# Scores of two heads issued as one interleaved group on two row strips, with fewer warming products

### Which function is being tuned?

```python
qkv = x @ w_qkv.T + b_qkv
q, k, v = (layer_norm(dwconv3x3(t, w)) * g + b for each of q, k, v)   # 12 heads, head size 16
attn = einsum('bqc,bkc->bqk', q * scale, k)        # 256 x 256 scores for each head
rel_h = einsum('bhwc,hkc->bhwk', r_q, Rh)
rel_w = einsum('bhwc,wkc->bhwk', r_q, Rw)
attn = softmax(attn + rel_h[..., :, None] + rel_w[..., None, :])
o = attn @ v + q
x = x + o @ w_proj.T + b_proj
```

### What does the change do?

There are four parts. The scores of heads 2p and 2p+1 are issued together, with the products alternating between the two heads and so between two strips of 32 partitions and two banks; the group of heads h+1 and h+2 is issued in the turn of an odd head h, once VectorE has read both banks. The turns of heads 0, 1, 2, 10 and 11 have a warming product; before, those of heads 0, 1, 2, 3, 5, 7, 9 and 11 had one. At the start of the program the seven warming products are spread over more waits (4, then 3, become 4, 1, 1 and 1). GpSimd adds the projection's bias to x after the twelve heads' bias tiles, where it did it before building the constants of the second attention.

```diff
@@ GpSimd
             pool.tensor_scalar(rcbm[:, :], one_of_head, ...)
-            pool.wait_ge(ld["xtok"], 16)
-            pool.wait_ge(ld["rows"], 16)
-            bproj = rows[:, R_BPROJ:R_BPROJ + CH].unsqueeze(1).broadcast_to([128, TT, CH])
-            pool.tensor_tensor(xb[:, :, :], xtok[:, :, :], bproj, ALU.add).then_inc(S["xb_done"], 1)
...
                     pool.tensor_tensor(bias0[:, h % 2, it, :]..., rh, rw, ALU.add).then_inc(S["bias_done"], 1)
+            pool.wait_ge(ld["xtok"], 16)
+            pool.wait_ge(ld["rows"], 16)
+            bproj = rows[:, R_BPROJ:R_BPROJ + CH].unsqueeze(1).broadcast_to([128, TT, CH])
+            pool.tensor_tensor(xb[:, :, :], xtok[:, :, :], bproj, ALU.add).then_inc(S["xb_done"], 1)
@@ TensorE
             keep_warm(4, zeros[:, 0:128], zeros[:, 0:TOK], 7)
+            pe.wait_ge(ld["xT"], 16)
+            keep_warm(1, zeros[:, 0:128], zeros[:, 0:TOK], 7)
             pe.wait_ge(ld["cst0"], 16)
             pe.wait_ge(S["gn_steps"], 2)
             mm(bank[0][0:KC, 0:4], ...).then_inc(S["gn_grp"], 1)
-            keep_warm(3, zeros[:, 0:128], zeros[:, 0:TOK], 7)
+            keep_warm(1, zeros[:, 0:128], zeros[:, 0:TOK], 7)
+            pe.wait_ge(S["gn_log"], 1)
+            keep_warm(1, zeros[:, 0:128], zeros[:, 0:TOK], 7)
...
-            def score0(h):
-                t, r = h // 4, slice(32 * (h % 4), 32 * (h % 4 + 1))
+            def score_pair(p):
+                t = p // 2
                 pe.wait_ge(S["qparts_done"], t + 1)
                 pe.wait_ge(S["klo_done"], t + 1)
-                if h == 1:
+                if p == 0:
                     pe.wait_ge(S["nrm_done"], 4)
-                if h >= 2:
-                    pe.wait_ge(S["nscore_done"], TT * (h - 1))
-                for it in range(TT):
-                    q = qparts[t][r, it * 128:(it + 1) * 128]
-                    dst = halves(SCORE_BANK[h % 2], TOK)[:, it, :]
-                    mm(dst, q, khigh[t][r, :], start=True, stop=False)
-                    last = mm(dst, q, klow[t][r, :], start=False, stop=True)
-                last.then_inc(S["score_done"], 1)
+                else:
+                    pe.wait_ge(S["nscore_done"], TT * 2 * p)
+                for it in range(TT):
+                    for keys in (khigh, klow):
+                        for h in (2 * p, 2 * p + 1):
+                            r = slice(32 * (h % 4), 32 * (h % 4 + 1))
+                            last = mm(halves(SCORE_BANK[h % 2], TOK)[:, it, :], qparts[t][r, it * 128:(it + 1) * 128], keys[t][r, :],
+                                      start=(keys is khigh), stop=(keys is klow))
+                            if it == TT - 1 and keys is klow:
+                                last.then_inc(S["score_done"], 1)
...
-                if h < 3 or h % 2:
+                if h < 3 or h > 9:
                     keep_warm(1, ident, cst0[:, 0:TOK], PT_BANK[h % 2])
...
-            score0(0)
+            score_pair(0)
             variance(4, 4)
...
             for h in range(HEADS0):
-                if h + 1 < HEADS0:
-                    score0(h + 1)
+                if h % 2 and h + 1 < HEADS0:
+                    score_pair((h + 1) // 2)
                 if h >= 2:
                     values0(h - 2)
```

### What did one profiled run look like?

How to read it: one execution, slowest core, us unless ns; L and a number is a source line. 1 busy time by engine, 2 the same in 40 slices (tenths; PEclk the granted TensorE clock), 3 DMA queues, 4 the chain that set the end, 5 groups by cost and what they waited for, 6 DMA issues and landing times.

```text
span 166.8 us, 2896 instructions
## 1 busy us (share of the span) xinstructions
PE 157.2 (94%) x995; PEld 136.0 (81%) x995; DVE 116.1 (70%) x291; ACT 92.1 (55%) x217; POOL 89.0 (53%) x113
## 2 busy tenths in 40 slices
PE   7699999999999978997999999998999999999992
PEld 5378476578787766885998897998899999999992
DVE  0638699698979846596587635385499797976752
ACT  3123607689696882590898635286256675653500
POOL 8499964578386502991556493008926448091000
PEclk9999999999999999999999999999999999999999
DMA  5950042216600000630000270026528748500001
GB/s 157 309 183 0 2 141 62 75 56 154 273 4 0 0 0 0 190 147 0 0 2 4 41 290 0 4 49 284 189 46 285 194 156 271 182 13 0 4 0 47
DMA packets 6404, 15.91 MB, mean 95 GB/s; under 512 B 1358, under 2 KB 3702, under 8 KB 6390
## 3 DMA queue, kind: packets, MB, share of 16 engines
q1 hardware_dynamic: 6102, 15.27, 28.8%
q10 hardware_dynamic: 288, 0.45, 0.8%
HBM read 14.72 MB, written 0.96 MB: 94 GB/s over the span
## 4 chain that ended last, share of the span: by engine, by line
PE 80%; POOL 8%; DMA 3%; DVE 3%; ACT 2%; issue 2%; ACTq 0%; POOLq 0%; DVEq 0%
PE bank L1310 18%; PE bank L1334 11%; PE bank L1335 5%; PE bank L1000 5%; PE bank L968 5%; PE bank L1088 4%; PE bank L1197 4%; POOL wsplit L348 4%; DMA cols<-in_cols 3%; PE bank L1061 3%; PE bank L1076 3%; PE bank L1230 2%; PE bank L1204 2%; POOL tapw L305 2%; PE bank L1024 2%; POOL wsplit L376 2%
## 5 line engine op out<-in xcount | busy, mean ns | idle before, releaser
L348 POOL TENSOR_TENSOR wsplit<-wraw,wsplit 128x768 fp32r<-128x768 f32 (+2 forms) x18 | 35.3, 1983 | 37.0 <-ACT wsplit L423 16.9
L1310 PE MATMUL bank<-xparts,wsplit 128*128 128x256 f32 x240 | 31.0, 285 | 1.0 <-issue 0.9
L1310 PEld LDWEIGHTS bank<-xparts,wsplit 128*128 128x128 f32 x240 | 29.4, 191 | 1.7 <-ACT wsplit L423 1.2
L1334 PE MATMUL bank<-wsplit,parts 128*128 128x384 f32 x96 | 27.7, 358 | 0.0
L423 ACT ACTIVATE wsplit<-wraw 128x1536 fp32r<-128x1536 f32 (+1 forms) x16 | 21.1, 1329 | 9.9 <-PE bank L1335 7.4
L335 POOL TENSOR_TENSOR attn<-relt 128x256 f32<-128x256 f32 x24 | 18.8, 807 | 11.2 <-DVE nmax L738 7.5
L1335 PE MATMUL bank<-wsplit,parts 128*128 128x192 f32 x96 | 24.0, 250 | 0.0
L597 ACT ACTIVATE parts<-bank 128x512 fp32r<-128x512 f32 x24 | 14.3, 598 | 13.6 <-PE bank L1310 13.4
L1335 PEld LDWEIGHTS bank<-wsplit,parts 128*128 128x128 f32 x96 | 18.3, 191 | 0.0
L891 DVE SCALAR_TENSOR_TENSOR parts<-bank,parts 128x512 fp32r<-128x512 f32 x24 | 15.5, 681 | 4.0 <-ACT parts L597 4.0
L1334 PEld LDWEIGHTS bank<-wsplit,parts 128*128 128x128 f32 x96 | 18.1, 188 | 0.0
(11 more groups left out here) (191 smaller groups left out, 304.4 us busy)
## 6 DMA issues: line engine op xcount, KB each, us to landing
wraw<-in_wexp SPq DMA_DIRECT2D x8, 768.0 KB, 4.7
wraw<-in_wexp SPq DMA_DIRECT2D x8, 576.0 KB, 4.8
cst<-in_cst SPq DMA_DIRECT2D x1, 544.0 KB, 7.1
rel_products<-ubuf SPq DMA_DIRECT2D x2, 248.0 KB, 2.0
wqkv<-in_wqkv SPq DMA_DIRECT2D x1, 432.0 KB, 5.5
cst<-in_cst ACTq DMA_DIRECT2D x1, 376.5 KB, 4.3
w1cat<-in_w1cat SPq DMA_DIRECT2D x1, 336.0 KB, 6.3
wqkv<-in_wp SPq DMA_DIRECT2D x3, 96.0 KB
```

The source lines that it names most:

```text
L348: pool.tensor_tensor(w[:, 1, a:b], wraw[0:p, e % 2, a:b], w[:, 0, a:b].bitcast(fp32), ALU.subtract).then_inc(S[done], 1)
L1310: last = mm(halves(UP_BANK[u % 4], TOK)[:, i, :], wt, x[:, :], start=(n == 0), stop=(n == len(terms) - 1))
L1334: mm(y, h_hi[:, e % 2, hh, t], w[:, :, c], start=(hh == 0), stop=False)
```

### What were the times without the change?

| | us |
|---|---|
| median of 3 runs | 168.9 |
| lowest and highest | 167.91, 169.0 |
| the profiled execution | 168.67 |
| its span in the profile | 166.8 |
| TensorE busy in the span | 157.2 (94%) |
| VectorE busy | 116.1 (70%) |
| ScalarE busy | 92.1 (55%) |
| GpSimd busy | 89.0 (53%) |

### Did it help?

New time over old: 0.9908, so faster.

| | us |
|---|---|
| median of 13 runs, kernel before | 168.69 |
| median of 13 runs, kernel after | 167.26 |
| lowest before, lowest after | 167.91, 166.88 |
| ratio after / before | 0.9908, 95% interval 0.9879 to 0.9938 |
| the profiled execution after, and its span | 166.88, 165.1 |

The ratio makes 1.55 us of 168.69, by its interval 1.05 to 2.04 us. The medians of the table differ by 1.43 us, as they are taken over all 13 runs.

A forecast was written before the change was run, and what follows sets the result against it. The prediction took TensorE to set the pace in the first attention (busy 25.13 of 25.21 us), with VectorE's idle time limiting the gain. Only the 2.4 us there counted: 168.9 - 2.4 = 166.5 us, between 165.1 and 168.2.

The forecast's parts named there:

- TensorE would lose 2.3 to 5 us of work: First attention: 1.3 us from three fewer warming products plus 1 to 3.7 us from pairing scores leave TensorE.
- six pairs at 1.34 - 0.7 us: First attention's scores: two heads took 1.34 us, about 0.7 if strips run side by side; six pairs save up to 3.7.
- VectorE would give back less, at most its idle time: First attention (31.56 to 56.77): VectorE, busy 21.69 us with 3.52 us idle, can give back at most 3.5 us.
- 2.4 us would arrive: First attention: of TensorE's 2.3 to 5 us less work, 2.4 us shortens the kernel; everything after moves up.
- a wait of VectorE for the next pair's scores: First attention: next pair starts once both banks are read; meanwhile VectorE has just one subtraction, 0.69 us.
- the likeliest of the three outcomes: Whole kernel: faster by over 1%, chance 0.70, against 0.24 for within 1% and 0.06 for slower by over 1%.
- The start's warming products would be free: Program start: moving the warming products should cost and gain nothing, as the granted clock is 1.00.
- Moving GpSimd's bias addition would be free: GpSimd: the later bias addition should cost nothing, since GpSimd waits 3.7 us for the relative products afterwards.
- The rival, 0.31 us for each change of strip and 172.5 us: Scores: each product costs 0.31 us, a pair 2.5 instead of 1.34; six add 7; about 172.5 us; slower by over 1%: 0.06.

### Why was the prediction right, and which terms were off?

**Main cause.** The change made the kernel 1.55 us faster (ratio 0.9908 of 168.69 us; the medians are 168.69 and 167.26) because the scores of two heads on two strips of 32 partitions are computed side by side: the eight products of two heads take 0.67 us, as long as four of one head did. That the pair carries the gain was shown. With the old warming products put back between the scores and the pair kept, the ratio was 0.9896; with the old warming products put back at the start and the pair kept, it was 0.9912. Both kernels also kept the later bias addition on GpSimd. The fewer warming products alone brought nothing measurable in the time (1.0006). That the pair does it by the overlap, and not by its new place in the order, is read from the traces. No kernel had the pair without the overlap. But TensorE was idle for only 0.14 us of the score stage before (from VectorE's first reading of scores to the end of the last head's low part), so a new order of the same work could have brought little there, and the pair alone took 3.76 us of work off it (27.85 to 24.09).

**TensorE would lose 2.3 to 5 us of work: right, at the upper end.** It lost 5.03 us in the score stage, 3.76 by the pair and 1.27 by the warming products. The upper end was summed a little low, as six pairs at 1.34 - 0.7 us make 3.8 and not 3.7. The prediction left open if the strips would run side by side; they do. The Trainium skill says so in "TensorEngine Tiling (Array Packing)", section "Key Properties": different tiles of the array can load weights and multiply in parallel. The trace agrees, with 0.67 us for eight products.

**VectorE would give back less, at most its idle time: right.** The prediction counted that idle time in a stretch that ended with head 9 and found 3.5 us; to the last head it is 3.69. The stage shrank by 1.81 us, and VectorE's idle time fell by 1.74. That VectorE holds TensorE up afterwards was shown from both sides. With 1.27 us of warming products put back on TensorE the stage changed by 0.04 us. With 3.05 us taken from VectorE (half of each low part left out) it shrank by a further 1.43 us. That is about half, so waits between VectorE, ScalarE and TensorE share the limit.

**2.4 us would arrive: mis-sized.** It was an estimate without a sum behind it, and it came close to the time by allowance and not by working. The term was 1.81 us in the profile and 1.55 in the timed runs, whose interval (1.05 to 2.04 us) holds the 1.81. What the prediction named as the cost, a wait of VectorE for the next pair's scores, was small: its waits for scores inside the stage fell from 3.22 to 0.73 us. What it did not name took part of that back: VectorE's waits for ScalarE's high parts rose from 0.16 to 0.86 us. The change came out 0.92% faster, so the likeliest of the three outcomes, faster by over 1% (0.70), was just missed, and the one within 1% (0.24) came.

The clock may have taken a part in the timed runs as well; the prediction took it as given from its 1.00 before. Six of the 13 runs after the change had a clock of 0.996 or more and took 166.88 to 167.21 us; four had 0.98 to 0.99 and took 167.26 to 168.70. Of the 48 runs of the kernel before that were taken beside the experiments 46 had at least 0.996. The five kernels with the pair, the change itself among them, had less in 29 of 49 runs, the old warming products put back or not. This is a coincidence in the runs and not a shown cause: the kernel before with only the new start had a lower clock in six of twelve runs too, and with only the fewer warming products in three of ten. In an execution of the pair issued head after head the granted clock fell to 0.50 after a stretch with TensorE busy 0.79 of 2 us, and the stage took 26.93 instead of 26.18 us. In the profiled execution after the change TensorE was busy 0.78 of 2 us in the same place and the clock stayed at 1.00. The Trainium skill names a clock gate that follows TensorE's activity, in "TensorE: Matmul & The Clock Gate", section "Part 1: The HAM clock gate". The trace agrees in the first of these two executions, with 0.50 after that stretch, and shows in the second that the stretch alone does not bring it about.

**The start's warming products would be free: missed.** Spread over more waits, alone on the kernel before, they brought a ratio of 0.9959 (0.9919 to 0.9999), about 0.7 us, without making the best run faster. The prediction's reason, a granted clock of 1.00, does not hold for the start: the trace has no record of the clock there, and the first record, of 1.00, began 4.8 us into the span in the profile before but 10.3 and 10.6 us into it in two other executions with the same start. In those two the second group of warming products took 2.91 us instead of 1.54. With the new start the record began at 4.8 to 6.3 us in all five profiles. The runs of before at a clock of 0.996 and more spread over 168.29 to 170.84 us, those with only the new start over 168.39 to 168.97. With six such runs on the one side the gain is the least certain number here, and the other six of that kernel took 172.86 us and more at a clock of 0.97 or less.

**Moving GpSimd's bias addition would be free.** After the change it runs at 51.91 us, for 1.00 us, and is done 8 us before VectorE uses its result at 60.94. It was not tried alone.

**The rival, 0.31 us for each change of strip and 172.5 us: fell.** Eight products with seven changes of strip take 0.67 us, not 2.5. (By its own terms the rival's time would be 168.9 + 7 - 1.3 = 174.6 us; the 2.1 us of slack that led to 172.5 were not worked out.)

### What carries over to other kernels?

Products with a short contraction are worth issuing in groups on different strips of partitions. Before counting the gain, add up the busy time of the next engine over the exact same stretch: its idle time is the most that can come back, and here half of it did. An engine made faster than its neighbours waits. Here the kernels with a TensorE that waits also ran more often at a lower clock, for a reason that was not shown, so a distribution of runs says more than the best profile. And a granted clock printed as 1.00 at the start of a span is worth a check against the durations of equal products there.

### What did the runs show of the hardware that was not expected?

- Two strips overlapped just as well when one head's four products were issued wholly ahead of the other's: 0.68 us for eight, against 0.67 in alternation.
- The same six records of products on zeros at the start took 1.54 us in one execution and 2.91 us in another. The first record of the granted clock begins 4.8 us into the span in the fast one and 10.3 us into it in the slow one, and the views print 1.00 for the time ahead of it as well. The products took 617 ns or more ahead of that record and mostly 379 ns behind it. Ahead of the slow group TensorE had been idle for 1.02 us, ahead of the fast one for 0.89 us, but in a third execution, slow too, for only 0.84 us, so that the length of this wait does not decide it. What does was not found.
- A stretch with TensorE busy 0.79 of 2 us was followed by a granted clock of 0.50 in one execution, and the same stretch (0.78 of 2 us) by 1.00 in another. In a third the clock stood at 0.50 from 46 to 48 us after TensorE had been busy 1.88 of the 2 us from 42 to 44. In the first and third the score stage took 26.93 and 27.04 us, at a mean clock of 0.94, against 26.18 us at 1.00.
- Halving the columns of VectorE's subtraction from 512 to 256 took it from 0.69 to 0.42 us, so by an estimate from these two sizes 0.15 us of each is not for columns (0.42 - 0.27).
